# One order for the second norm's additions, scalings and gatings, and a table of routed rows written by indirect transfers

## The edit

There are two parts. In the first, the order of VectorE's work on the second norm becomes: additions and statistics of sequence 0, additions of the first two tiles of sequence 1, scaling of 0, additions and statistics of the rest of 1 and of 2, the gating of the first hidden piece, scaling of 1, a gating, scaling of 2, three gatings, additions and statistics of 3, a gating, scaling of 3. TensorE runs one piece more of the shared expert ahead of the last projection, and turns the last sequence after one piece of the next. The banks of the projections are reordered, and with them what the third tile waits for.

In the second part, the matmuls that build the table go, and their one-hot matrices with them. In their place POOL writes each pair's row number and weight (8 bytes) into a table in DRAM by 32 indirect transfers of 128 rows; it is filled with spare rows first, and five loads bring it back in the two layouts that are needed.

```diff
 def proj_bank(t):
-    return (ps[:, 4, 0:C], ps[:, 5, 0:C], ps[:, 6, 0:C], ps7[:, 0:C], ps[:, 2, 0:C], ps[:, 3, 0:C])[
-        t % NPROJ if t < 2 * NPROJ else t % TT]
+    if t >= 2 * NPROJ:
+        return (ps[:, 4, 0:C], ps[:, 5, 0:C], ps[:, 6, 0:C], ps7[:, 0:C])[t % TT]
+    return (ps[:, 4, 0:C], ps[:, 5, 0:C], ps7[:, 0:C], ps[:, 2, 0:C], ps[:, 3, 0:C], ps[:, 6, 0:C])[t % NPROJ]
...
 # TensorE, project
                     if t == 2:
+                        pe.wait_ge(S["rest_evac"], NU)
+                    if t == NPROJ - 1:
                         pe.wait_ge(S["o_evac"], NU)
...
 # TensorE, order
             pe.wait_ge(S["x2_ready"], 2 * NPROJ)
-            shared_up(0, 1, 4)
+            shared_up(0, 1, 5)
             project(3)
-            shared_up(0, 4, IT)
-            for b in range(1, B):
-                turn_xn(b)
+            shared_up(0, 5, IT)
+            turn_xn(1)
+            turn_xn(2)
             shared_up(1, 0, 1)
+            turn_xn(3)
...
             shared_up(2)
-            fill_table(0)
             shared_down(1)
             shared_up(3)
-            fill_table(1)
-            shared_down(2, 0, TT // 2)
-            pick_lanes()
-            shared_down(2, TT // 2, TT)
+            shared_down(2)
             shared_down(3)
...
 # SyncE
-            sp.wait_ge(S["routed"], 1)
+            sp.wait_ge(S["placed"], 16 * TOP * NT)
+            for j in range(4):
+                sp.dma_start(by_piece[j * QUARTER:(j + 1) * QUARTER],
+                             slot_rows.rearrange("(q c i) w -> c q i w", q=4, c=QUARTER)).then_inc(S["table_in"], 16)
+            sp.dma_start(by_lane, slot_rows.rearrange("(p i) w -> p i w", p=P)).then_inc(S["table_in"], 16)
+            sp.wait_ge(S["pieces_ready"], 1)
             expert_load(NE - 1)
...
 # GpSimd
+            pool.wait_ge(S["spares_out"], 16)
+            for k in range(TOP):
+                pool.wait_ge(S["place_ready"], k + 1)
+                for t in range(NT):
+                    pool.indirect_dma_start(out=slot_rows, out_offset=bass.IndirectOffsetOnAxis(place_row[:, k, t:t + 1], 0),
+                                            in_=rows_of[:, k, t, :], in_offset=None).then_inc(S["placed"], 16)
...
 # VectorE, second norm
-            second_norm(0, ahead=2)
-            second_norm(1, begun=2, ahead=2)
+            residual_stats(0)
+            residual(TT)
+            residual(TT + 1)
+            scaled(0)
+            reciprocals(NGRP - 1)
+            residual_stats(1, begun=2)
+            residual_stats(2)
             shared_hidden(0, 0, 1)
+            scaled(1)
+            shared_hidden(0, 1, 2)
             dve.wait_ge(S["num_in"], 16 * NQ * (NGRP + 2))
             dve.wait_ge(S["den_in"], 16 * NQ * (NGRP + 2))
-            second_norm(2, begun=2)
-            shared_hidden(0, 1, 4)
-            second_norm(3)
-            shared_hidden(0, 4, IT)
+            scaled(2)
+            shared_hidden(0, 2, 5)
+            residual_stats(3)
+            shared_hidden(0, 5, IT)
+            scaled(3)
             shared_hidden(1, 0, 1)
...
 # VectorE, routing
-            table_parts(0)
-            table_lanes(0, 0, 2)
+            places(0)
+            places(1)
             shared_out(0)
             shared_hidden(2)
-            table_lanes(0, 2, 4)
-            table_parts(1)
-            table_lanes(1, 0, 2)
             shared_out(1)
             shared_hidden(3)
-            table_lanes(1, 2, 4)
             finish_table()
-            piece_rows()
             shared_out(2)
```

More of the change, by code:

```diff
@@ L190, in program @@
         xn_rows = nc.dram_tensor("xn_rows", (NTOK, C), F32, kind="Internal").ap()
+        slot_rows = nc.dram_tensor("slot_rows", (P * NSLOT, 2), F32, kind="Internal").ap()
         ps = ctx.enter_context(nc.psum_tensor("ps", [P, 7, 512], F32))
@@ L277, in program @@
         rd = sb("rd", [P, NT])
-        weight = sb("weight", [P, TOP, NT])
         tile_expert = sb("tile_expert", [P, NSLOT], U32)
         result_row = sb("result_row", [P, NSLOT], U32)
-        slot_weight = router[:, 0:NSLOT]
+        slot_weight = router[:, 2 * NSLOT:3 * NSLOT]
+        by_lane = router[:, 0:2 * NSLOT].rearrange("p (i w) -> p i w", w=2)
+        by_piece = router[:, P:P + 8 * NSLOT].rearrange("p (q i w) -> p q i w", q=4, w=2)
         rt_end = [(NE - 1) * WE]
@@ L311, in program @@
         from_tile = rt(NT, NSLOT + 1)
-        row_in = rt(NT, 2 * NSLOT)
-        in_lane = rt(2, 4, P)
-        lanes = in_lane.rearrange("p a b c -> p (a b c)")
+        rows_of = rt(TOP * NT * 2).rearrange("p (k t w) -> p k t w", k=TOP, w=2)
+        weight = rows_of[:, :, :, 1]
+        place = rt(TOP, NT)
+        place_row = rt(TOP * NT).bitcast(U32).rearrange("p (k t) -> p k t", k=TOP)
+        spares = rt(2 * NSLOT).rearrange("p (i w) -> p i w", w=2)
+        lanes = rt(2 * 4 * P)
         passed = lanes[:, 0:E8 * NT].rearrange("p (e t) -> p e t", e=E8)
@@ L319, in program @@
         running = lanes[:, 4 * P:4 * P + 2 * (LEAD + NT) * E8].rearrange("p (b t e) -> p b t e", b=2, t=LEAD + NT)
-        table = rt(NSLOT)
-        empty = rt(NSLOT)
-        result_at = rt(NSLOT)
+        back = rt(4 * NSLOT).rearrange("p (q i) -> p q i", q=4)
         weights = arena[:, 0:(NE + 1) * WE].rearrange("p (e w) -> p e w", e=NE + 1)
@@ L337, in program @@
         QUARTER, PIECE = P // 4, C // 4
-        pick = wp[:, :, :].rearrange("p k (q t) -> p (k q) t", q=2)
-        back = bv[:, 2, 0:NSLOT]
         piece_row = bv[:, 2, NSLOT:NSLOT + 4 * NSLOT].bitcast(U32).rearrange("p (q i) -> p q i", q=4)
@@ L356, in program @@
                  "pool_chain proj_mm xn_turned xn_freed x2_ready tanh_done bias_gated x_biased wr_ready logits_mm logits_out logits_turned gap_ready exp2_done "
-                 "first_rows rows_out took_ready counts_mm counts_out lane_ready table_mm table_out "
+                 "first_rows rows_out took_ready counts_mm counts_out "
                  "shared_load routed_load route_load up_mm silu_done h_done rest_zeros down_mm acc_done gathered0 gathered1 xT_ready "
-                 "copied up2_mm silu2_done h2_done down2_mm y_ready scattered based routed pick_ready picked pieces_ready").split()
+                 "copied up2_mm silu2_done h2_done down2_mm y_ready scattered based spares_set spares_out place_ready placed table_in pieces_set pieces_ready").split()
         S = {n: sem(n) for n in names}
@@ L681, in _ @@
                     expert_load(e)
+                if e == 1:
+                    sp.wait_ge(S["spares_set"], 1)
+                    sp.dma_start(slot_rows.rearrange("(p i) w -> p i w", p=P), spares).then_inc(S["spares_out"], 16)
             sp.wait_ge(S["down_mm"], 1)
             expert_load(LENT)
-            sp.wait_ge(S["routed"], 1)
+            sp.wait_ge(S["placed"], 16 * TOP * NT)
[4 more added lines that the diff above has]
+            sp.wait_ge(S["pieces_ready"], 1)
             expert_load(NE - 1)
@@ L914, in project @@
                     if t == 2:
+                        pe.wait_ge(S["rest_evac"], NU)
+                    if t == NPROJ - 1:
                         pe.wait_ge(S["o_evac"], NU)
                     if t >= NPROJ:
-                        pe.wait_ge(S["x2_ready"], t - NPROJ + 1)
+                        pe.wait_ge(S["x2_ready"], t - NPROJ + 1 if t < 2 * NPROJ else 2 * NPROJ)
                     for k in range(2):
@@ L937, in shared_up @@
                         pe.wait_ge(S["h_done"], k0 - 1)
-                    elif k0 == 0:
-                        pe.wait_ge(S["xn_freed"], 2)
+                    if it == 0:
+                        pe.wait_ge(S["xn_freed"], 2 * tb + 2)
                     for j, w0 in enumerate((it * P, I + REST + it * P) if it < WHOLE else (it * P,)):
@@ L947, in shared_down @@
             def shared_down(tb, t0=0, t1=TT):
-                if tb == B - 1 and t0 == 0:
-                    pe.wait_ge(S["pieces_ready"], 1)
-                elif tb and t0 == 0:
+                if 0 < tb < B - 1 and t0 == 0:
                     pe.wait_ge(S["acc_done"], tb)
@@ L969, in count_tokens @@
                 mm.then_inc(S["counts_mm"], 1)
[L971 to L987, removed]
             def up_part(b, w, out):
@@ L1233, in _ @@
             deviations(3 + B, 2, 3)
-            shared_silu(0, 1, 4)
+            shared_silu(0, 1, IT)
             deviations(4 + B, 3, 4)
-            shared_silu(0, 4, IT)
-            for b in range(1, B):
-                xn_out(b)
+            xn_out(1)
+            xn_out(2)
             shared_silu(1, 0, 1)
+            xn_out(3)
             act.wait_ge(S["logits_mm"], 1)
@@ L1249, in _ @@
             shared_silu(3)
-            act.wait_ge(S["table_mm"], 8)
-            act.activation(table, ps7[:, 0:NSLOT], ACT.Copy)
-            act.activation(slot_weight[:, :], ps7[:, NSLOT:2 * NSLOT], ACT.Copy).then_inc(S["table_out"], 1)
             def expert_of(i):
@@ L1443, in _ @@
             pool.wait_ge(S["logits_turned"], 1)
```

(47 more changed lines are left out.)

## The computation

```python
x = x + tanh(g_xattn[0]) * xattn(layernorm(x), ctx_512, ...)   # 16 heads; ends in y @ Wp + bp
h = layernorm(x)                                               # the second norm
x = x + tanh(g_ffn[0]) * ffn(h, ...)

def expert(h, g, u, d): return (silu(h @ g.T) * (h @ u.T)) @ d.T      # hidden width 704
def ffn(h):
    out = expert(h, sg, su, sd)                                # the shared expert
    probs = softmax(h @ wr.T + rb)
    scores, idx = top_k(probs, 2); scores = scores / scores.sum(-1)
    w = sum(scores[..., None] * one_hot(idx, 7), axis=-2)
    for e in range(7): out = out + w[..., e:e + 1] * expert(h, rg[e], ru[e], rd[e])
    return out
```

## The kernel as it stood

| | |
|---|---|
| time, median of 3 runs | 1291.86 us (1291.1 to 1291.98) |
| the profiled execution: its own time, and its span | 1290.73 us, 1289.0 us |
| TensorE (PE) busy with matmuls | 1260.3 us, 98% of the span |
| VectorE (DVE), ScalarE (ACT), GpSimd (POOL) busy | 898.5 us, 851.2 us, 498.6 us |
| second norm, shared expert and routing | about 839 to 992 us of the span |
| loop over the 38 routed tiles, PE busy throughout | about 992 to 1289 us |
| places of the pairs known, table begun on DVE (L1786) | at 914.51 us |
| gathering transfer on POOL (L1457), 152 of them | 960 ns each |
| adding transfer on POOL (L1467), 38 of them | 1612 ns each |
| DMA engines busy, 890 to 940 us (weights of the experts) | 1.04 to 1.05 in each 10 us |

### One profiled run, no edit

The page is one execution under the profiler, slowest core; times in us unless marked ns, Lnnn a source line. Parts: engine busy times, 40 slices in busy tenths (PEclk is TensorE's granted clock), DMA queues, the critical chain, the costliest instruction groups (busy, mean ns, idle before and its releaser), DMA issues.

```text
span 1289.0 us, 23726 instructions
## 1 busy us (share of the span) xinstructions
PE 1260.3 (98%) x7876; PEld 691.5 (54%) x7877; DVE 898.5 (70%) x1787; ACT 851.2 (66%) x1243; POOL 498.6 (39%) x747
## 2 busy tenths in 40 slices
PE   8999999999999999999999999989999999999997
PEld 5655333333333333333333333255568999999996
DVE  6788899999999999999999999474532222222221
ACT  4654788888888888888888888833202555455552
POOL 5575211241242232232422422330004777777772
PEclk9999899999999999999999999999999999999999
DMA  7784322432433423423324334336925222222221
GB/s 238 234 251 146 98 85 86 106 116 83 119 99 89 137 87 108 124 83 106 110 84 121 101 89 140 120 99 166 213 59 148 33 35 36 34 34 38 35 34 21
DMA packets 94905, 133.58 MB, mean 104 GB/s; under 512 B 23212, under 2 KB 58156, under 8 KB 94683
## 3 DMA queue, kind: packets, MB, share of 16 engines
q1 hardware_dynamic: 83162, 122.16, 33.4%
q0 software_dynamic: 10336, 9.97, 5.3%
q10 hardware_dynamic: 1312, 0.27, 0.1%
HBM read 84.36 MB, written 47.55 MB: 102 GB/s over the span
## 4 chain that ended last, share of the span: by engine, by line
PE 90%; issue 1%; DVE 1%; DMA 1%; ACT 1%; POOL 0%; POOLq 0%; SPq 0%; DVEq 0%; ACTq 0%
PE ps L833 18%; PE ps L992 14%; PE ps L813 14%; PE ps L709 13%; PE ps L1021 8%; PE ps L943 6%; PE ps L958 3%; PE ps L816 3%; PE ps L721 2%; PE ps L787 2%; PE ps L717 2%; PE ps L713 1%; PE ps L919 1%; DMA arena<-rowst 1%; PE ps L801 1%
## 5 line engine op out<-in xcount | busy, mean ns | idle before, releaser
L1521 DVE TENSOR_REDUCE mx<-ps 128x1 f32<-128x512 f32 (+3 forms) x960 | 594.1, 652 | 44.9 <-PE ps L709 17.9
L1183 ACT ACTIVATE arena<-ps 128x1024 f32<-128x1024 f32 (+1 forms) x512 | 480.4, 989 | 66.1 <-PE ps L813 58.5
L833 PE MATMUL ps<-arena 128*32 128x512 f32 (+3 forms) x2048 | 272.3, 565 | 0.8 <-ACT rowst L1121 0.4
L1401 POOL TENSOR_SCALAR_AFFINE_SELECT arena<-arena 128x128 f32<-128x128 f32 x256 | 75.3, 294 | 489.9 <-ACT arena L1183 483.6
L709 PE MATMUL ps<-arena 96*128 96x512 bf16 x576 | 197.3, 382 | 1.9 <-DMA arena<-k_parts 1.4
L813 PE MATMUL ps<-arena 98*128 98x512 bf16 x624 | 197.8, 380 | 1.1 <-DMA arena<-rowst 1.1
L1457 POOL DMA_INDIRECT wp<-xn_rows,bv x152 | 146.0, 960 | 132.4 <-DVE bv L1825 85.1
L992 PEld LDWEIGHTS ps<-work,arena 128*128 128x128 f32 x1672 | 192.7, 192 | 2.0
L992 PE MATMUL ps<-work,arena 128*128 128x128 f32 x1672 | 192.8, 275 | 0.0
L833 PEld LDWEIGHTS ps<-arena 128*32 128x32 f32 x2048 | 54.1, 108 | 103.1 <-issue 86.5
L709 PEld LDWEIGHTS ps<-arena 96*128 96x128 bf16 x576 | 53.8, 97 | 96.1 <-DVE mx L1521 55.6
(11 more groups left out here) (195 smaller groups left out, 1480.7 us busy)
## 6 DMA issues: line engine op xcount, KB each, us to landing
o_parts<-work SPq DMA_DIRECT2D x63, 256.0 KB, 3.1
arena<-in_experts SPq DMA_DIRECT2D x56, 176.0 KB, 14.6
arena<-k_parts SPq DMA_DIRECT2D x48, 198.1 KB, 3.1
arena<-k_parts SPq DMA_DIRECT2D x48, 132.1 KB, 2.8
arena<-in_experts SPq DMA_DIRECT2D x7, 768.0 KB, 18.5
k_parts<-work SPq DMA_DIRECT2D x16, 300.0 KB, 4.0
q_parts<-work SPq DMA_DIRECT2D x12, 384.0 KB, 3.1
arena<-q_parts SPq DMA_DIRECT2D x48, 96.0 KB, 2.2
```

Of the source, the lines that this page charges most:

```text
L833: mm = pe.matmul(ps[32 * q:32 * q + VW, 6, first:T], vst[:, r % VR, TT + kt if cross else kt, :], pr[:, c0:c0 + T - first], start=(phase = ...
L1183: act.activation(pr[:, c0:c0 + n], ps[:, 2 * (g % 2):2 * (g % 2) + 2, :].rearrange("p b n -> p (b n)")[:, 0:n], ACT.Exp, scale=SCALE).then ...
L1401: pool.affine_select(out=exps, in_=exps, pattern=[[1, P]], compare_op=ALU.is_ge, fill=0.0, base=0, channel_multiplier=-1).then_inc(S["mask ...
L1521: return dve.tensor_reduce(m, out, AX_X, ALU.max)
```

## Timing with the edit

Faster: a run takes 0.81% less time than it did.

| | before | changed | 
|---|---|---|
| time, median | 1290.48 us (10 runs, 1288.75 to 1292.52) | 1279.9 us (9 runs, 1277.99 to 1283.04) |
| profiled execution, time | 1290.73 us | 1280.57 us |
| its span | 1289.0 us | 1278.8 us |

The ratio of the changed kernel to the one before is 0.9919, with a 95% interval of 0.9908 to 0.9929. The change saves about 10.5 us.

What follows compares the result with a forecast made beforehand. TensorE was taken to bound this stage and the loop behind it; 5.5 us from the new order plus 8.8 us from removed matmuls made 14.3 us, 1277.6 us from 1291.86, predicted as 1278 us, between 1273 and 1290 us.

Steps and rivals of the forecast that it cites:

- The table's matmuls: TensorE, filling the table twice and picking lanes: taking these matmuls away gives 8.8 us, all on the path.
- The writes on GpSimd: 32 writes at a gathering transfer's pace take 41 us from about 911 us; table ready near 961 us, path hidden.
- The strongest way to the other side: Small writes at 1612 ns plus pause, landing late: table about 985 us, kernel 1297 us; over 0.2% slower has chance 0.08.
- The order of the second norm: TensorE's wait before the shared expert's second piece and the slow clock behind it go: about 5.5 us gained.
- VectorE's twelfth addition: TensorE waits 4.2 us for it before the shared expert's second piece; the new order makes it before scaling sequence 1.
- a few tenths of new waits for gatings: New TensorE waits for gatings under the new order, a few tenths of a us, taken off the first part's gain.

## Looking back

### Why the prediction was right, and where it was off

**The main cause.** The prediction said 1278 us; measured were 1279.9 us against 1290.48 us. The kernel is faster mainly because TensorE no longer builds the table by matmuls. From the token counts to the start of the last sequence's down products it has no idle time in the changed kernel and 0.5 us in the one before, and it needs 69.29 us in place of 78.31 us, which is 9.02 us of the 10.2 us between the spans. The written table alone, with the old order of the norm, gave this stage the same 69.29 us. Putting matmuls of the same size back, twice the number of the large ones, with nobody waiting for them, made it 15.19 us longer; the right number comes to 8.0 us by that.

**How near the time came is in part luck.** The forecast gain was 14.3 us and the measured one about 10.5 us. The forecast starts from 1291.86 us, the median of three runs; over ten runs the kernel before took 1290.48 us. So 1.4 us of the shortfall don't show in the time itself, which is off by 1.9 us.

**The table's matmuls: right.** The prediction took 8.8 us, mostly from the time between the products on either side of them. It was 9.02 us, the same in the kernel with that part alone. As it took the time between the neighbours and not a count of rows, it was safe from the trace's two rows for each f32 matmul.

**The writes on GpSimd: right in pace, late by 5 us, hidden as said.** The prediction took the pace of a gathering transfer, 0.97 us and a pause of 0.30 us, for a write of 8 bytes a row, and set aside that of the adding one (1612 ns). The 32 writes took 40.6 us, against 41 us forecast, though the DMA engines were 1.04 to 1.05 busy with weights for the first half of them. They started at 916.6 us where the prediction had 911: 4.4 us because the stage before gave that much less than it thought, the rest because the first write followed the known places by 3.4 us and not 2. The table was ready at 965.7 us, not 961, and the writes didn't set that: VectorE's gatings of sequence 3, which follow TensorE, ended at 964.4 us, and by the run with eight more writes the loaded table was there some 2 us before. TensorE reached the first routed tile at 983.66 us where the prediction had 978. Of that, 4.4 us are again the stage before; the rest is a reading, since the prediction counted from 992 us and the trace of the kernel before has this matmul at 993.91 us. TensorE was to have about 4 us to spare and had 4.6 us; eight more writes, which put the load of the last expert off by 9.5 us, made it wait for 4.6 us. The strongest way to the other side, slow writes that delay the routed tiles, did not happen.

**The order of the second norm: the mechanism held, its size was off.** The prediction gave it 5.5 us: TensorE's wait of 4.2 us for VectorE's twelfth addition and 1.7 us of slow clock, "less a few tenths of new waits for gatings". Both went as said, and a wait of 0.8 us that it had not counted went too. The few tenths were 5.1 us in three waits, and the stage from the projection to the token counts gave 1.15 us; with the new order alone the kernel's ratio to the one before was 0.9989 (0.9979 to 0.9998), some 1.4 us. What stands in the trace in place of the few tenths:

- 1.5 us for a gating product behind the scaling of sequence 2. The scaling took 4.93 us beside GpSimd's products, where four scalings took 1.38 us without. The trace before had this already: the scalings of sequence 1 took 3.73 us and those of sequence 2 4.76 us beside GpSimd's products. In three other profiles with the new order the scaling took 4.28, 4.28 and 4.03 us, and the wait was 0.9, 0.9 and 0.6 us. The Trainium skill, "SBUF — State Buffer", section "Who interferes with whom", says that VectorE in a two-port mode, which a tensor_scalar can enter, contends with GpSimd for a shared pair of ports: whoever issues first has it for the whole instruction, and the other is blocked. The trace agrees in the lengths beside and without GpSimd (one scaling took 0.41 us without, and 1.11 to 1.49 us beside products of 1.27 us); which mode the scalings ran in isn't shown, and no run here took GpSimd's work away.
- 1.4 us for a bank of turned rows, which ScalarE empties only after a table load (1.28 us) and the square root for sequence 3.
- 2.2 us for the last turned rows, which ScalarE copies only after another table load and a Silu.

The last two were not in the sum at all: its few tenths were for gatings on VectorE, and ScalarE's order was left out. That changes too, because the turning of the last sequence now lies behind a piece whose Silu loads a table. With these two orders on ScalarE mended and the gating moved ahead of the scaling, the same stage took 60.20 us in place of 64.91 us, and the kernel 1274.37 us, ratio 0.9868 (0.9844 to 0.9892). That shows that the three waits together are what the first part lost; moving the gating alone showed no gain in the time (1280.03 us), so how they share it is open.

### What to carry to other kernels

Where one engine is busy without a gap, work taken from it shows in full in the time, and may come back as a longer path elsewhere, as long as that path has a margin that is read beforehand: here 41 us of transfers cost nothing, with 4.6 us to spare at its end. When a wait is taken out by a new order on one engine, go through the order of each of the others with the new times before counting the gain, table loads of ScalarE included; here the next waits in line were as long together, 5.1 us, as the two removed, 5.0 us. Take the cost of an operation from the rows in which its neighbours run as they will, not from its fastest rows. One profile of a stage can differ by a microsecond from the next of the same program, so judge a step of that size by more than one.

### What the runs showed of the hardware

- An indirect write of 128 rows of 8 bytes took GpSimd 0.97 us and a pause of 0.30 us, the same as a gather of 128 rows of 256 bytes, and this pace did not slow down while other transfers kept the DMA engines busy throughout. From issue to landing it took 1.7 to 15.2 us, 2.8 us in the median.
- After a wait of 2.2 us the granted clock behind it was whole in three of five profiles with that wait and 0.83 of a 10 us window in the other two, though the same instructions led up to it but for one moved product or none. After waits of 4.2 us (two profiles) and 4.6 us (one) it fell each time: in the stretches of 2 to 4 us read behind them it was between 0.50 (1.2 GHz throughout) and 0.75, and 1.7 to 3 us were lost. The Trainium skill, "TensorE: Matmul & The Clock Gate", section "What's actually happening", says that how many of a kernel's first matmuls run at the lower clock varies from run to run of the same kernel. That is about the rise of the clock at the start; here it is the fall behind a wait that varied, between the changed kernel (whole) and the one with eight more writes (0.83), whose programs are the same up to there.
